# The end of the cell in a new order, value groups of eight in the masked layer, and extra products in the openings

**Profiler page.** The page is one execution under the profiler, slowest core; times in us unless marked ns, Lnnn a source line. Parts: engine busy times, 40 slices in busy tenths (PEclk is TensorE's granted clock), DMA queues, the critical chain, the costliest instruction groups (busy, mean ns, idle before and its releaser), DMA issues. The chain is left out here.

```text
span 654.1 us, 14485 instructions; the slowest of 8 cores (652.8 to 654.1 us)
## 1 busy us (share of the span) xinstructions
PE 596.4 (91%) x5157; PEld 375.7 (57%) x5157; DVE 452.4 (69%) x1316; ACT 386.9 (59%) x998; POOL 183.7 (28%) x245
## 2 busy tenths in 40 slices
PE   4799999999998799999985899999999996998996
PEld 2535565565645466676652256566655553558975
DVE  3589888888872588888877978778788833553412
ACT  2615676677776277777760056666766672784641
POOL 6221504115051276666750024033000001700000
PEclk9977999999999699999985589999999997898999
DMA  4699372494636100000001022703710002600000
GB/s 138 142 186 204 56 195 61 98 225 89 198 64 180 24 2 1 2 3 2 1 3 45 1 74 57 174 5 77 167 24 2 1 3 76 182 2 1 1 2 14
DMA packets 30775, 45.46 MB, mean 69 GB/s; under 512 B 10590, under 2 KB 17638, under 8 KB 30704
## 3 DMA queue, kind: packets, MB, share of 16 engines
q1 hardware_dynamic: 29752, 44.21, 28.4%
q10 hardware_dynamic: 952, 0.32, 0.2%
HBM read 34.12 MB, written 10.00 MB: 67 GB/s over the span
## 5 line engine op out<-in xcount | busy, mean ns | idle before, releaser
L1046 ACT ACTIVATE x_probs<-x_act_ps 128x400 f32<-128x400 f32 (+1 forms) x384 | 178.7, 505 | 72.6 <-PE x_act_ps L892 68.2
L863 PE MATMUL x_dve_ps<-x_k_st,x_q_st 96*100 96x512 bf16 (+1 forms) x384 | 152.1, 407 | 11.3 <-DVE x_o_ps L1100 5.1
L1111 DVE CUSTOM_DVE_ANT_0 x_piece_masked<-x_dve_ps,x_mask_q 100x512 bf16<-100x512 f32 (+1 forms) x192 | 117.7, 656 | 27.4 <-PE x_dve_ps L863 24.9
L892 PE MATMUL x_act_ps<-x_q_st,x_k_st 102*128 102x200 bf16 (+1 forms) x768 | 129.1, 252 | 1.9 <-ACT x_probs L1046 1.2
L1114 DVE TENSOR_REDUCE x_max_parts<-x_dve_ps 100x1 f32<-100x512 f32 (+1 forms) x192 | 114.5, 651 | 18.3 <-PE x_dve_ps L863 16.1
L892 PEld LDWEIGHTS x_act_ps<-x_q_st,x_k_st 102*128 102x128 bf16 (+1 forms) x768 | 69.1, 99 | 62.1 <-ACT x_probs L1046 10.9
L906 PE MATMUL x_o_ps<-x_probs,x_v 128*18 128x200 f32 x1536 | 84.0, 336 | 2.2 <-ACT x_probs L1046 1.9
L863 PEld LDWEIGHTS x_dve_ps<-x_k_st,x_q_st 96*100 96x100 bf16 x384 | 49.3, 129 | 37.4 <-DVE x_max_parts L1114 14.1
L888 PE MATMUL x_act_ps<-x_mask_k,ident_bf 128*128 128x400 bf16 x192 | 65.2, 339 | 0.5 <-ACT x_q_st L1037 0.5
L906 PEld LDWEIGHTS x_o_ps<-x_probs,x_v 128*18 128x18 f32 x1536 | 35.5, 97 | 35.6 <-ACT x_probs L1046 21.8
L1476 POOL TENSOR_TENSOR cell_probs<-cell_probs,cell_sums 100x400 f32<-100x400 f32 x48 | 40.9, 853 | 35.1 <-DVE cell_sums L1663 35.1
(11 more groups left out here) (261 smaller groups left out, 979.7 us busy)
## 6 DMA issues: line engine op xcount, KB each, us to landing
x_k_st<-x_k_dram SPq DMA_DIRECT2D x42, 361.0 KB, 7.3
x_k_dram<-x_k_parts SPq DMA_DIRECT2D x24, 361.0 KB, 5.9
x_ctx_raw<-in_ctx SPq DMA_DIRECT2D x8, 704.0 KB
x_k_st<-x_k_dram SPq DMA_DIRECT2D x12, 180.5 KB, 5.3
moe_w<-in_L_ffn_w SPq DMA_DIRECT2D x1, 2048.0 KB, 10.6
x_q_st<-x_q_dram SPq DMA_DIRECT2D x36, 50.0 KB, 2.3
x_q_dram<-x_q_par SPq DMA_DIRECT2D x6, 150.0 KB, 2.1
cell_Wq<-in_L_ffn_Wq SPq DMA_DIRECT2D x1, 384.0 KB
```

The lines of the kernel that those rows point to most:

```text
L863: nc.tensor.matmul(dve_bank(("max", n, i))[0:S, 0:w], q_st[r][0:SPLIT, h // 2, (h % 2) * S:(h % 2) * S + S], k_st[r][0:SPLIT, h // 2, c0:c ...
L892: mm = nc.tensor.matmul(out[:, t * 2 * S:(t + 1) * 2 * S], k_st[r][0:FOLD, pair0 + t, ch * P:ch * P + k], q_st[r][0:FOLD, pair0 + t, :], s ...
L1046: nc.scalar.activation(probs[i % (2 * GROUP)][0:k, :], act_bank(("exp", n, i))[0:k, 0:4 * S], ACT.Exp, scale=SCALE).then_inc(xs.exp_out, 1)
L1111: nc.vector.tensor_tensor_reduce(piece_masked[:, i % 2, 0:w], piece, mask_q[:, c0:c0 + w], 1.0, LEAST, ALU.add, ALU.max, max_parts[:, h, j ...
```

**Starting point.**

| | before |
|---|---|
| median of 3 runs | 656.46 us (656.44 to 695.23) |
| the profiled execution's own time | 655.85 us |
| its span in the trace, slowest core | 654.1 us (652.8 to 654.1) |
| busy: TensorE products | 596.4 us (91%) |
| busy: VectorE | 452.4 us (69%) |
| busy: ScalarE | 386.9 us (59%) |
| busy: GpSimd | 183.7 us (28%) |
| granted TensorE clock, mean of each core | 0.933 to 0.935 of full speed |

**Computes.**

```python
x = x + tanh(g_xattn[0]) * xattn0(norm(x), ctx)          # softmax over 1444 keys, no mask
x = x + tanh(g_ffn[0])   * cell(norm(x))                 # six attention nodes of 8 heads, then a norm
x = x + tanh(g_xattn[1]) * xattn1(norm(x), ctx, mask)    # the same attention, masked
x = x + tanh(g_ffn[1])   * moe_block(norm(x))

def cell(x):                                             # nodes -1..5, S = 100, D = 128
    for c in range(6):
        q, k, v = (ew[c, j] * (nodes[src[j]] @ We[edge[j]] + be[edge[j]]) for j in range(3))
        nodes[c] = act_w[c] * mha(q, k, v, Wq[c], Wk[c], Wv[c], Wo[c]) + q
    return layernorm(nodes[5], ln_g, ln_b)
```

**Change tried.** Cell: the drain is in a new order. The queries' chain starts one slot earlier, and its small products go to bank J[2], the one for values. The closing norm is cut into "stats", "scaled" and "added", at the slots that `NORM_OUT` lists; for sequences 1 and 2 GpSimd does the three operations of "added". In the drain ScalarE copies `oT` before it takes other banks, and it places both halves of the picked queries, where VectorE placed the second.

Cross-attention: in the masked layer the values' products run for eight slots at a time, with 16 buffers of probabilities in place of 8. `keep_running` issues products of 480 columns whose result nobody reads: one behind each of the last ten maxima of each layer's opening, and, in the masked layer, four before the maxima's parts are turned and five before the first scores.

```diff
+def keep_running(nc, sh, bank, count):
+
+    for _ in range(count):
+        nc.tensor.matmul(bank[:, 0:5 * SPLIT], sh.ident_bf[:, :], sh.pick[:, 0, 0:5, :].rearrange("d p r -> d (p r)"),
+                         start=True, stop=True)
...
-        probs = [sb(f"probs{r}", [P, 4 * S]) for r in range(8)]
+        GROUP = 8 if masked else 4
+        VALUES = SLOTS // GROUP
+        probs = [sb(f"probs{r}", [P, 4 * S]) for r in range(2 * GROUP)]
...
-        GROUP = 4
-        VALUES = SLOTS // GROUP
+        def products_until(n, w):
+
+            return SLOTS // 4 * min(n, lo) + VALUES * (n - lo) + w if n >= lo else SLOTS // 4 * n + w
 
...
-        SUMS = 1
+        SUMS, RUNNING = 1, 14
...
                 def turn_parts(n, f):
 
                     use = ("place", n, f)
+                    act_bank_free(use)
+                    if (n, f) == (B, 0):
+                        keep_running(nc, sh, act_ps[2], 4)
                     pe.wait_ge(xs.parts_out, 2 * n + f + 1)
-                    act_bank_free(use)
                     for p in range(PAIRS // 2):
...
                     f, ch, pair0 = of_slot(i)
                     k, r = chunk_keys(ch), n % 3
+                    if (n, i) == (B, 0):
+                        keep_running(nc, sh, act_ps[2], 5)
                     if i % HALF == 0:
...
                         for n, i in maxima_at(b, s):
                             max_piece(n, i)
+                            if not runs(b) and i >= RUNNING:
+                                if layer == 0:
+                                    pe.wait_ge(xs.prep_out, 2 * PREP)
+                                keep_running(nc, sh, act_ps[2], 1)
...
                 def exponentials(n, i):
                     k = chunk_keys(of_slot(i)[1])
-                    after(act, xs.pv_mm, (n * SLOTS + i) // GROUP - 1)
+                    after(act, xs.pv_mm, products_until(n, i // GROUP - 1))
...
-    NEXT_NORM = UNITS * STEPS + 1
-    NEXT_NORMED, NEXT_TURN, NEXT_PRODUCT, NEXT_PLACE = (NEXT_NORM + k for k in (1, 2, 3, 4))
+    NEXT_NORM, NEXT_TURN, NEXT_PRODUCT, NEXT_PLACE = (TOTAL + k for k in (0, 1, 2, 4))
+
+
+    NORM_OUT = {TOTAL - 2: (("stats", 0),), TOTAL - 1: (("scaled", 0), ("added", 0)), TOTAL: (("stats", 1),),
+                TOTAL + 1: (("scaled", 1),), TOTAL + 3: (("stats", 2),), TOTAL + 4: (("stats", 3), ("scaled", 2)),
+                TOTAL + 5: (("scaled", 3), ("added", 3))}
+    POOL_ADDED = {TOTAL + 1: 1, TOTAL + 4: 2}
...
-        z, last, y = cw.z, sb("last", [S, B, D]), sb("y", [S, D])
+        z, last, y = cw.z, sb("last", [S, B, D]), sb("y", [S, B, D])
...
-        ln_out = LayerNorm(c, nc, "cell_ln_out", S, sh.minus_half, 1)
+        ln_out = [LayerNorm(c, nc, f"cell_ln_out{r}", S, sh.minus_half, 1) for r in range(2)]
...
+        OUT_STEPS, ADD_STEPS = 3, 4
         CLEAR = (-4, -3)
-        q_bank = s_ps[0]
+        pick_banks = J[2], s_ps[0]
+        q_bank = J[2]
...
+                add_chain = Chain(pool, y_added, 3)
+
+                def add_out(b):
+
+                    pool.wait_ge(y_scaled, b)
+                    x, part = sh.x[:, b, :], y[:, b, :]
+                    add_chain.begin(b - 1)
+                    add_chain.link(nc.gpsimd.tensor_tensor(part, part, cw.gain[:, :], ALU.mult))
+                    add_chain.link(nc.gpsimd.tensor_tensor(part, part, cw.shift[:, :], ALU.add))
+                    add_chain.link(nc.gpsimd.tensor_tensor(x, x, part, ALU.add))
+                    add_chain.end()
...
-                    m = step_at(t, -1)
-                    if m is not None and STEPS <= m < STEPS + B:
-                        pool.wait_ge(out_var, m % B + 1)
-                        ln_out.inverse_root(nc).then_inc(out_rstd, 1)
-                    if t == NEXT_NORMED:
+                    if t == NEXT_NORM:
                         xs.root(nc, pool, B)
+                    for what, b in NORM_OUT.get(t, ()):
+                        if what == "stats":
+                            pool.wait_ge(out_var, b + 1)
+                            ln_out[b % 2].inverse_root(nc).then_inc(out_rstd, 1)
+                    if t in POOL_ADDED:
+                        add_out(POOL_ADDED[t])
 
             @block.tensor
             def _(pe):
@@ -1587,12 +1626,14 @@
                     for bank, what, m in products(t, LATE):
                         product(bank, what, m)
                     if t == NEXT_TURN:
-                        pe.wait_ge(exp_done, TOTAL)
+                        pe.wait_ge(out[2], len(order[2]))
                         xs.turn_tokens(nc, pe, q_bank, B).then_inc(q_mm, 1)
                     if t == NEXT_PRODUCT:
                         pe.wait_ge(q_read, 1)
                         xs.query_product(nc, q_bank, B).then_inc(q_mm, 1)
-                        xs.pick_q(nc, pe, s_ps, B)
+                    if t == NEXT_PLACE:
+                        pe.wait_ge(exp_done, TOTAL)
+                        xs.pick_q(nc, pe, pick_banks, B)
 
             @block.scalar
             def _(act):
@@ -1634,22 +1675,26 @@
                 act.wait_ge(cw.loaded, cw.LOADS)
                 act.wait_ge(cw.scaled, cw.SCALED)
                 for t in SLOTS:
+                    m = step_at(t, COPY_OUT)
+                    if m is not None and t >= TOTAL and m < STEPS:
+                        copy_out(m)
                     for bank, what, m in products(t, EARLY):
                         take(bank, what, m)
                     m = step_at(t, COPY_OUT)
-                    if m is not None and 0 <= m < STEPS:
+                    if m is not None and t < TOTAL and m >= 0:
                         copy_out(m)
                     if unit_at(t, TURN) is not None:
                         transposed(t - TURN)
                     if unit_at(t, EXP) is not None:
                         exponentials(t - EXP)
                     if t == NEXT_PLACE:
-                        xs.place_q_act(nc, act, s_ps[0], B, 0)
+                        for half, bank in enumerate(pick_banks):
+                            xs.place_q_act(nc, act, bank, B, half)
 
             @block.vector
             def _(dve):
                 chains = xs.chains(dve)
-                chain_in, chain_out = Chain(dve, in_chain, 3), Chain(dve, out_chain, OUT_STEPS)
+                chain_in, chain_out, chain_y = Chain(dve, in_chain, 3), Chain(dve, out_chain, OUT_STEPS), Chain(dve, y_chain, ADD_STEPS)
 
                 def maxima(u):
                     dve.wait_ge(s_mm, u + 1)
@@ -1683,25 +1728,29 @@
                                                       ALU.mult, ALU.add)
                     ins.then_inc(out[bank], 1)
 
-                def norm_out(m, part):
-
-                    b = m % B
-                    x = sh.x[:, b, :]
-                    if part == 0:
+                def norm_out(what, b):
+
+                    x, ln, part = sh.x[:, b, :], ln_out[b % 2], y[:, b, :]
+                    by_pool = b in POOL_ADDED.values()
+                    if what == "stats":
                         chain_out.begin(b)
-                        dve.wait_ge(out[1], use[1]["last", m] + 1)
-                        norm_sums(chain_out, nc, last[:, b:b + 1, :], ln_out)
-                    if part == 1:
-                        norm_variance(chain_out, nc, ln_out, L0_LN_EPS, out_var)
-                    if part == 2:
+                        dve.wait_ge(out[1], use[1]["last", STEPS + b] + 1)
+                        norm_sums(chain_out, nc, last[:, b:b + 1, :], ln)
+                        norm_variance(chain_out, nc, ln, L0_LN_EPS, out_var)
+                        chain_out.end()
+                    if what == "scaled":
                         dve.wait_ge(out_rstd, b + 1)
-                        chain_out.link(nc.vector.tensor_scalar(y[:, :], last[:, b, :], ln_out.mv[:, 0, 0:1], ln_out.rstd[:, 0:1],
-                                                               ALU.subtract, ALU.mult))
-                    if part == 3:
-                        chain_out.link(nc.vector.tensor_tensor(y[:, :], y[:, :], cw.gain[:, :], ALU.mult))
-                        chain_out.link(nc.vector.tensor_tensor(y[:, :], y[:, :], cw.shift[:, :], ALU.add))
-                        chain_out.link(nc.vector.tensor_tensor(x, x, y[:, :], ALU.add))
-                        chain_out.end()
+                        ins = nc.vector.tensor_scalar(part, last[:, b, :], ln.mv[:, 0, 0:1], ln.rstd[:, 0:1], ALU.subtract, ALU.mult)
+                        if by_pool:
+                            ins.then_inc(y_scaled, 1)
+                        else:
+                            chain_y.begin(0 if b == 0 else 1)
+                            chain_y.link(ins)
+                    if what == "added":
+                        chain_y.link(nc.vector.tensor_tensor(part, part, cw.gain[:, :], ALU.mult))
+                        chain_y.link(nc.vector.tensor_tensor(part, part, cw.shift[:, :], ALU.add))
```

(31 more changed lines are left out.)

**Effect.** The kernel now needs 1.3% less time.

The changed kernel took 648.13 us (median of 4 runs, 646.09 to 649.63) where the kernel before took 656.62 us. The ratio is 0.9867, with a 95% interval of 0.9836 to 0.9897: by the ratio 8.7 us less, with an uncertainty of 2 us (the two medians lie 8.5 us apart). That is faster than before by more than the measurement is uncertain, and within 2%. The profiled execution took 646.09 us.

The account below looks back on a forecast made before the run. Bounds: a chain of small operations at the cell's end, VectorE with TensorE at half clock in the masked opening, TensorE later. Gains of 5, 3, 1.5 and 0.5 us sum to 10: 656.5 - 10 = 646.5 us, between 641 and 652.

Parts of the forecast that it names:

- 5 us at the cell's end: Cell's end: earlier queries' chain, last norm no longer behind the placing, GpSimd taking two norms' tails; 5 us less.
- 3 us by the groups of eight: Masked layer: 0.15 us saved for each of 24 groups fewer, 3.6 us, less 0.7 for a longer last group; 3 us.
- 2 us by the extra products: Openings: clock may rise before the first scores; 1.5 us in the masked opening, 0.5 in the unmasked.
- the norm behind the placing: Cell's end: last closing norm ends after VectorE's placing of queries; taking it off the path gives 2.6 us.
- 2 us for the rest: Cell's end: earlier chain start gives perhaps 3 us, less about 1 for two placings in a row on ScalarE.
- GpSimd's share of the norms: Cell's end: GpSimd takes two of the norms' tails; counted within the 5 us, no size of its own.
- that loss in the maxima: Masked opening: extra products delay the maxima while the clock is low; deducted within the 1.5 us, not sized separately.
- The way to the other side: Openings and masked layer: extra products delay maxima without raising the clock, longer groups starve ScalarE and VectorE; 659 us, slower 0.03.
- the prediction's 0.5 us: Unmasked opening: extra products may raise the clock before the first scores, giving 0.5 us.

**Why the prediction was right, and where a size was off.**

The prediction was 646.5 us, between 641 and 652, as a sum of three gains: 5 us at the cell's end, 3 us by the groups of eight, 2 us by the extra products. The measured 648.13 us, by the ratio 8.7 us less than the kernel before on the same chip, lies inside. With each part measured by itself the gains are 4.1 us at the cell's end, 2.0 to 2.9 us by the groups and 1.8 to 2.6 us by the extra products. Each gain came from the place that the prediction named, but that the size of the second came near is luck, as said below.

**The main cause is the cell's new end, and in it that VectorE no longer places queries.** With the cell's new end alone the kernel took 652.75 us, 4.1 us less (with an uncertainty of 1 us); in every trace that has it whole, the way from the last node's first transposed output to the next stage is 15.9 to 16.6 us and not 20.1 to 20.9. With the second placing given back to VectorE, all else as changed, that way was 18.6 to 19.2 us and the kernel took 651.29 us, 3 us more: VectorE waited 2.00 us for the gathered rows, placed for 1.17 us, and had 3.3 us of norms still before it. This is the worth of the placing in the new order; in the kernel before, where VectorE waited 0.99 us ahead of it, it was not measured by itself. The remaining 1.5 us are left for the new order, which no run took apart further: the queries' chain began 5.37 us behind the first transposed output where it had begun 8.26 us behind it. The prediction had 2.6 us for the norm behind the placing and 2 us for the rest, which is 4.6 us, and took 5. The mechanism was right; the 5 us were 0.9 us too large, 0.4 us of it by that rounding up, and this is the term that was mis-sized.

**GpSimd's share of the norms brings nothing.** The prediction counted it among what goes off the path. With all norms on VectorE the kernel took 647.35 us, the same as with the share within the uncertainty of 2 to 3 us, and the cell's end took 15.9 to 16.6 us, as with it. GpSimd needs 0.45 us for an operation that takes VectorE 0.29 us, and while it runs, VectorE's own operations of the same kind take 0.50 and 0.56 us. The Trainium skill, GPSIMD Engine Reference, section 1, Specifications, says that GpSimd's interfaces to SBUF are shared with VectorE and that instructions of VectorE with two inputs in SBUF contend with it; the trace agrees, with those 0.56 and 0.50 us against 0.29.

**The groups of eight: 3 us predicted, 2.0 to 2.9 measured, by misses that cancel.** The prediction gave 0.15 us for each of 24 group ends saved, less 0.7 us for a longer last group. Alone they brought 2.9 us (654.25 against 657.1 us in that comparison), on top of the cell's end 2.8 us, and on top of both other parts 2.0 us, each with an uncertainty of 1 to 2 us. In the traces the masked scores are 3.1 us shorter with groups of eight, and the tail is 0.7 us longer, 2.8 and not 2.1, as predicted: 2.4 us in sum. In most places a group end spared is worth 0.22 us and more, which for 24 of them would be over 5 us. Against that, in slots 41 to 48 of 48 only about 0.05 us is saved, since the products that turn the maxima's parts had stood right behind a value group, where they cost 0.21 us, and now stand alone and cost 0.36 us. And slots 17 to 24 lose 1.6 us over the four sequences: in the first, behind a group of eight, ScalarE stands idle for 1.90 us where it was 1.21, and TensorE then waits 0.45 us for it. The prediction had neither; that its 3 us came near is luck. The Trainium skill, TensorEngine Tiling (Array Packing), section Key Properties, says that a change of the tiling mode drains TensorE; the value products go to four column tiles at a time and the scores do not. By that rule a group pays at both its ends, which the 0.22 us for each group spared agree with, though no run here shows the drain by itself; in the same places the rows also change from bf16 to f32.

**The extra products: 2 us predicted, 1.8 us measured with groups of eight and 2.6 us with groups of four.** The uncertainty of these two is about 2 us, and it is the traces that carry the claim. The products raise the clock before the scores begin: it is at 1.00 from 362 us and not from 380 us, and the masked scores are 2.3 to 3.1 us shorter. Of this 1.1 us is given back in the opening. The prediction expected that loss in the maxima, while the clock is low; nearly all of it is in fact at the first score. Its input is placed only 0.05 us later than without the products, but it starts 2.2 us behind the placing in place of 1.2 us, with six extra products just ahead of it. The Trainium skill, TensorE: Matmul & The Clock Gate, section What's actually happening, says that the throttled clock is the default and that activity releases it. The trace agrees: TensorE was busy for all of 358 to 362 us before the clock rose to 1.00, and in the kernel without these products the first 4 us of scores still ran at 0.50.

**The way to the other side came in one half, and small.** The prediction's 659 us needed extra products that delay the maxima without a rise of the clock, and starved engines behind longer groups. The clock rose ahead of the masked scores on every core of the profiled run. ScalarE is starved behind the longer groups, and in slots 17 to 24 that reaches TensorE, as told above; it costs less than the other slots gain, and the scores' stage is shorter on all cores.

**What to carry to other kernels.**

In the drain of a pipeline, look for an instruction that waits in one engine's order ahead of work that is ready: taking one placing of 1.17 us from VectorE and giving it to an engine with nothing else to do was worth nearly 3 us, since the 2.00 us wait went with it. Giving operations to a second engine is worth less than their count says: measure the other engine's operations beside it. A longer group of work spares its ends, but look at what stands behind it: in slots 17 to 24 of three of the four sequences TensorE waited for other engines where it had not waited, or less, and these slots ate nearly half of what the groups could have brought. A few products that nobody reads can be worth their time just before a dense stage that would start at half clock. Six of them between the last input and the first real product cost 1.0 us here; a kernel with fewer at that place was not tried.

**What was not expected of the hardware.**

The unmasked layer gained less evenly than the prediction's 0.5 us says: from its first score to the cell's first maximum it is 170.9 to 172.9 us on the cores of the kernel before, and 170.1 to 170.9 us on those of the change, while its opening went from 17.2 to 17.4 us to 17.4 to 18.0 us. Some cores thus gain 2 us and some nothing. In the kernel before, the four cores whose clock rises 2.6 to 3.5 us behind their first score take 170.9 to 171.1 us, and the four whose clock rises 5.2 to 5.9 us behind it take 172.6 to 172.9 us. In the change it rises 5 to 7 us ahead of the first score on all eight; on core 0 it is at 0.50 once more from 52.2 to 55.6 us, and that core is the slowest of the eight in this stage, with 170.9 us. The start of the first maximum, which hangs on the loads, differs between cores by 2 us (33.3 to 35.2 us in the profiled run), which may be a part of why the four runs of the change lie 3.5 us apart; in the comparison with all norms on VectorE seven runs of the kernel before lay 2.5 us apart (655.41 to 657.92). What makes up the rest stays open.
